# First layer's edge pass: TensorE issues the next quad's feature and query products ahead of the old quad's sums

### Which function is being tuned?

```python
q_dst = Q[dst] + rel_q[edge_type]
k_src = K[src] + rel_k[edge_type] + (time_emb @ Wt + bt)      # "times": feature product
v_src = V[src] + rel_v[edge_type]
euclid = sum(q_dst * k_src, per head) / sqrt(DH)              # "queries": Q[dst] by one-hot
m = _proj(_expmap(x, c), c)
man_dist = norm(m[src] - m[dst])                              # "points": m[src] - m[dst]
logits = alpha * euclid * decay - (1 - alpha) * hyp_beta * man_dist * decay
ex = exp(logits - seg_max[dst])
denom = segment_sum(ex, dst)                                  # "sums"
agg = segment_sum(v_src * ex, dst) / denom                    # "sums"
```

### What does the change do?

Before, TensorE's step c issued the sums of quad c-8, then all three products of quad c+1. After it, the step issues `p_t` and `p_q` of quad c+1, then the sums of quad c-8, then `p_m` of quad c+1. The instructions, their waits and their buffers are the same; the two transposes at the end of a step stay where they were.

```diff
@@ in edges0, TensorE's block @@
                     of = [held["blocks"][(c - 1) % 4 * QS + t if c else t] for t in range(QS)]
-                    r = c % RQ0 * QS
+                    held["of"] = of
                     pe.wait_ge(feat_in[c % 4], slot(i, c, 4, 16 * QS))
                     if i is not None or c >= 1:
                         pe.wait_ge(multiplied, nth0(i, c))
...
                     last.then_inc(queries, 1)
+
+                def point(i, c):
+                    of = held["of"]
+                    r = c % RQ0 * QS
                     pe.wait_ge(rows_in[c % RQ0], slot(i, c, RQ0, 16 * QS))
                     if i is not None or c >= 2:
                         pe.wait_ge(squared, nth0(i, c - 1))
...
                 def emit(i, c):
                     w = c - LAG0 - 1
+                    if live(i, c + 1):
+                        edge(i, c + 1)
                     if live(i, w):
                         pe.wait_ge(scaled, nth0(i, w + 1))
                         for h in range(2):
...
                             last.then_inc(sums, 1)
                     if live(i, c + 1):
-                        edge(i, c + 1)
+                        point(i, c + 1)
                     if c % LQ0 == 0 and live(i, c - LQ0):
...
                 edge(None, 0)
+                point(None, 0)
                 whole(pe, emit)
```

### What did one profiled run look like?

How to read it: one execution, slowest core, us unless ns; L and a number is a source line. 1 busy time by engine, 2 the same in 40 slices (tenths; PEclk the granted TensorE clock), 3 DMA queues, 4 the chain that set the end, 5 groups by cost and what they waited for, 6 DMA issues and landing times. The chain is left out here.

```text
span 3490.9 us, 61839 instructions
## 1 busy us (share of the span) xinstructions
PE 2534.2 (73%) x13376; PEld 1949.1 (56%) x13377; DVE 2522.9 (72%) x6098; ACT 1146.1 (33%) x3924; POOL 1842.2 (53%) x1849
## 2 busy tenths in 40 slices
PE   5997888888888878886368856667666777666253
PEld 3565666666666666664334436556665666656242
DVE  6434788888788878887555546777777877787568
ACT  1333454444545444453035521111111111111105
POOL 1001777677666776772000037777777777776012
PEclk8798999999999999997589988888888888888555
DMA  5276776566666665664000133333333333343301
GB/s 103 49 193 193 214 194 190 166 181 184 176 171 177 183 183 165 184 192 105 17 9 23 29 74 82 85 81 79 79 79 79 80 80 79 80 90 51 57 0 38
DMA packets 264753, 390.20 MB, mean 112 GB/s; under 512 B 80619, under 2 KB 179246, under 8 KB 260800
## 3 DMA queue, kind: packets, MB, share of 16 engines
q0 software_dynamic: 87584, 242.80, 27.3%
q1 hardware_dynamic: 164140, 138.87, 16.2%
q10 hardware_dynamic: 12788, 6.19, 0.7%
HBM read 346.60 MB, written 41.01 MB: 111 GB/s over the span
## 5 line engine op out<-in xcount | busy, mean ns | idle before, releaser
L1808 POOL DMA_INDIRECT pair<-d_table,e_idx x896 | 893.8, 998 | 728.8 <-ACT e_idx L1931 456.0
L1096 POOL DMA_INDIRECT pair<-d_table,e_idx x896 | 890.9, 994 | 374.6 <-issue 241.6
L1982 PE MATMUL e_p_x<-pair,iden 128*128 128x264 f32 x896 | 344.2, 472 | 242.4 <-DVE e_oht L1835 111.5
L1950 ACT COPY pair<-e_p_r 122x264 f32<-122x264 f32 x448 | 167.3, 378 | 866.2 <-PE e_p_r L2008 844.9
L1290 PE MATMUL e_p_t<-e_wbd,e_feat 128*128 128x512 f32 x448 | 255.6, 654 | 217.5 <-DVEq L1160 187.3
L2008 PE MATMUL e_p_r<-pair,e_oh 128*122 128x132 f32 x1792 | 285.1, 308 | 143.3 <-DVE pair L1864 143.3
L1984 PEld LDWEIGHTS e_p_x<-big,e_oht 128*128 128x128 f32 x1792 | 334.9, 231 | 46.7
L2008 PEld LDWEIGHTS e_p_r<-pair,e_oh 128*122 128x122 f32 x1792 | 250.7, 209 | 172.1 <-issue 148.9
L1984 PE MATMUL e_p_x<-big,e_oht 128*128 x1792 | 333.1, 318 | 0.0
L1294 PEld LDWEIGHTS e_p_q<-big,e_oht 128*128 128x128 f32 x1792 | 248.6, 201 | 115.5 <-issue 115.5
L1982 PEld LDWEIGHTS e_p_x<-pair,iden 128*128 128x128 f32 x896 | 163.5, 227 | 265.8 <-issue 144.9
(11 more groups left out here) (363 smaller groups left out, 4373.7 us busy)
## 6 DMA issues: line engine op xcount, KB each, us to landing
pair<-d_table,e_idx POOLq DMA_INDIRECT x1792
e_node<-d_node SPq DMA_DIRECT2D x112, 240.0 KB
e_node<-d_node SPq DMA_DIRECT2D x28, 960.0 KB
d_table<-tab_kmv SPq DMA_DIRECT2D x54, 360.0 KB
e_feat<-in_edge_attr SPq DMA_DIRECT2D x896, 16.0 KB
e_gate<-d_gate SPq DMA_DIRECT2D x448, 8.1 KB
d_decay<-pair SPq DMA_DIRECT2D x7, 512.0 KB, 4.8
e_decay<-d_decay SPq DMA_DIRECT2D x56, 64.0 KB
```

The lines of the kernel that those rows point to most:

```text
L1096: nc.gpsimd.indirect_dma_start(rows[:, c % RQ0 * QS + t, 0:3 * D], None, k.d_table0, bass.IndirectOffsetOnAxis(ap=idx[c // LQ0 % 3][:, c % ...
L1808: nc.gpsimd.indirect_dma_start(rows[:, r, :], None, k.d_table1, bass.IndirectOffsetOnAxis(ap=idx[c // LQ % 2][:, c % LQ * QS + t:c % LQ * ...
L1982: M(x[:, 2 * h:2 * h + 2, 0:W], k.iden[:, :], rows[:, r + 2 * h:r + 2 * h + 2, :], start=True, stop=False)
```

### What were the times without the change?

| | |
|---|---|
| time, median of 3 runs | 3479.26 us (3477.99 to 3490.55) |
| profiled execution, its own time | 3492.75 us |
| profiled execution, its span | 3490.9 us |
| busy in the span | PE 73%, PE weight load 56%, DVE 72%, POOL 53%, ACT 33% |
| mean granted TensorE clock | 0.861 |
| 800 to 1200 us (in the changed pass): busy | PE 334.50, DVE 329.74, POOL 274.03, ACT 191.88 us of 400 |
| 800 to 1200 us: granted clock | 0.95 |

### Did it help?

The edit cost 0.94% of the run time.

The changed kernel takes 3518.04 us, median of 10 runs (3498.39 to 3533.51), against 3481.89 us for the kernel before (10 runs, 3477.70 to 3493.52). The ratio is 1.0094, 95% interval 1.0068 to 1.0119, or about 33 us slower; the two medians themselves lie 36 us apart. Its profiled execution took 3513.43 us, its span is 3511.5 us (3490.9 before), its mean granted clock 0.866 (0.861 before). A single trace can't show how a kernel's times scatter from run to run, and part of that scatter lies outside the pass: VectorE's first key addition of the pass starts at 357.0 us in the trace before and at 348.2 us in the one after, ahead of anything that was changed. The pass itself, from VectorE's first key addition (L1151) to its last, takes 1254.9 us before and 1281.8 us after, 26.9 us more.

The account below looks back on a forecast made before the run. The prediction took VectorE to set the pace, with no gain from the earlier products. It added about 15 us for 14 loop-backs to 3479.3, giving 3494 us, likeliest within 0.5%; range 3479 to 3512 us.

Parts of the forecast that it names:

- TensorE's earlier products release nothing that VectorE lacks, so there is no gain: VectorE's first operation on a quad waits for no TensorE product; issuing p_t and p_q about 1 us earlier gains nothing.
- the eviction still fits, with 0.13 us to spare: Short quad: sums' eviction would end at 743.27 us, before VectorE's first addition for the old quad starts at 743.40.
- the way to a clear loss that the prediction named: Short quads' 0.13 us used up: 0.2 us in some 50 groups beside 1.3 us per loop-back, about 3508 us.
- Behind a return the eviction doesn't fit: Behind a loop-back: sums evicted at about 760.2 us against an addition at 759.07; VectorE loses about 1.1 us, 14 times.
- the start of the sums: Behind the loop-back worked out: sums would start at 758.32 us, after p_t takes 2.07 us, twice as long.
- the length of the sums: Behind the loop-back: sums would run about 1.5 us, as p_m does there (1.45), and be evicted 0.4 us later.
- the mis-sized term: Loss behind loop-backs: about 1.1 us at each of 14 returns, about 15 us or 0.4%.

### Why was the prediction wrong in size?

The main cause of the measured outcome: at each of the loop's 14 returns VectorE, which sets the pace, stalls some 6 us for nothing that the profile shows; TensorE idles for 5.6 to 6.4 us, its granted clock falls to 1.2 GHz, and behind the return it now runs two products before the old quad's sums. Their eviction comes after VectorE wants to add them, and VectorE loses 0.6 to 1.9 us each time, 21.8 us in all. The old order ran these sums ahead of the idle stretch, at the full clock. At the return where VectorE adds them from 759.07 us on, the trace of the kernel before has them evicted by 749.58 us:

```profile
748.07 1.09 PE L1314 MATMUL e_p_r<-pair,e_oh 128*122 128x136 f32 x8
...
748.90 0.68 ACT L1248 COPY e_bound<-e_p_r 122x272 f32<-122x272 f32 x2 [0.52 <-PE e_p_r L1314]
```

With the old order put back in the loop's first step alone (15 of 224 steps: the 14 behind a return and the loop's first entry) the kernel took 3485.78 us against 3484.05 for the kernel before; with the new order kept everywhere and TensorE fed six products that nobody reads through the return, 3484.67. Each of the two takes the loss away, so both the order and the low clock are needed for it. The same six products in the kernel before changed nothing (ratio 0.9993, 0.9970 to 1.0015), and with the new order in the loop's first step alone the kernel took 3501.63 us (ratio 1.0046, 1.0018 to 1.0075), with the same late evictions at all 14 returns.

Point by point:

- **TensorE's earlier products release nothing that VectorE lacks, so there is no gain: right.** In the trace of the kernel before, between 400 and 1500 us, VectorE never waited for either product. Its intervals from quad to quad, away from the returns, are 4.57, 5.33 and 5.8 us before the change and after it.
- **In the short quads (those that VectorE takes at the shortest interval, 4.57 us) the eviction still fits, with 0.13 us to spare: right.** In the changed kernel the one that was read had 0.15 us, and the short intervals stay at 4.57 us. With the new order in every step but the first of the loop, VectorE has no wait for the eviction between 400 and 1500 us. So the way to a clear loss that the prediction named, this room used up in some 50 groups, did not occur.
- **Behind a return the eviction doesn't fit: right in mechanism, and this is the step that was mis-sized.** The prediction took 1.1 us for each return, 15 us in all. The trace has (106.0 - 84.2) / 14 = 1.56 us on average, 21.8 us in all. In the fourth return, the one that was worked out, the start of the sums was hit: 3.58 us behind the feature product, 3.57 foretold. What failed was the length of the sums. It was borrowed from the point product that stood there before and took 1.45 us, because the clock rose while it ran (0.70 on average from 758 to 760 us); the sums took 2.02 us, wholly at the low clock (0.50 from 756 to 758 us). The eviction and VectorE's restart added 0.57 us instead of 0.4. Together 0.5 + 0.2 us, and 1.84 us lost instead of 1.1.
- **One return was taken for all 14.** The moment at which the clock rises wanders. In the trace of the kernel before, that same point product takes from 1.02 to 1.92 us over the 14 returns, 1.48 on average, so the 1.45 read at one of them was a fair middle; after the change the sums take 1.09 to 2.02, about 1.8 on average. The worst case was 1.86 us and came in 5 of 14 returns to within 0.02 us. Even the return with the sums at 1.09 us lost 0.58, because the two products ahead of them still took 2.07 and 1.53 us:

```profile
1179.28 2.07 PE L1290 MATMUL e_p_t<-e_wbd,e_feat 128*128 128x512 f32 x2 [5.74 <-DVEq L1160]
...
1181.15 1.53 PE L1294 MATMUL e_p_q<-big,e_oht 128*128 x8
...
1182.51 1.09 PE L1320 MATMUL e_p_r<-pair,e_oh 128*122 128x136 f32 x8
...
1183.34 0.68 ACT L1248 COPY e_bound<-e_p_r 122x272 f32<-122x272 f32 x2 [7.86 <-PE e_p_r L1320]
...
1184.17 0.30 DVE L1140 TENSOR_TENSOR big<-big,e_bound 120x136 f32 x1 [0.49 <-ACT e_bound L1248]
```

  The Trainium skill ("TensorE: Matmul & The Clock Gate", Part 1) says that the number of matmuls that run at the low clock differs between runs of one kernel. The trace shows a spread of the same kind between the returns of one run: 1.09 to 2.02 us for the same sums.
- **The range ended too low, and for this the mis-sized term is not enough.** The range stopped at 3512 us; the median was 3518.04. With 21.8 us in place of 15 the sum would have been 3479.3 + 21.8 = 3501 us, inside the range. Of the 33 us in that set of runs, 21.8 are the intervals behind the returns and about 5 lie elsewhere in the pass of the trace (26.9 in all), 3.9 of them in longer stalls of VectorE at the returns themselves (148.7 against 144.7 us in the 14, each counted from one key addition to the next). Those 3.9 us aren't explained: a second trace of the changed kernel has 147.0, and the kernel with the old order in the first step, which loses no time, 145.7. A second set of runs of the changed kernel on another chip gave 21.7 us, ratio 1.0062 (1.0035 to 1.0089) after 1.0094 (1.0068 to 1.0119). So 22 us are shown, and the cause of the rest of the first set's 33 us stays open. It may be scatter: the start of the pass alone moved between 333.6 and 357.0 us in seven traces, ahead of anything that the kernels differ in.

### What carries over to other kernels?

When work is moved behind other work on an engine with slack, look for its deadline at the consumer that sets the pace, and check it at the worst place of the loop: the first step behind a return, where TensorE here came out of an idle stretch at the low clock and its products took up to twice as long. A step's length is not to be borrowed from another operation that stood in the same place, if the clock rose during it; take all of the stretch at the low clock as the upper bound (here 1.9 us a return, 26 us in all), and read the length at every return rather than at one: the operation that is to be moved there may take longer than the one that stood there, on average too (1.8 us against 1.48). A move that is harmless in 209 of 224 steps can still cost the whole difference in the other 15, so the loop's first step may be treated by itself: with the old order kept in it alone, the loss was gone.

### What did the runs show of the hardware?

- VectorE idles 5.8 to 6.8 us at a return of its loop, against 1.48 us before a quad where it only loads the registers; by the difference, an estimate, some 4.5 us are the return. TensorE's low clock behind it is a second effect of the same return, and one that the old order hid: there VectorE's interval is 6.01 us at the low clock, and 6.01 to 6.02 us where six idle products held the clock up (6.24 once).
- Behind 5.6 us of idle time TensorE's granted clock was 0.50, and it stayed there through 756 to 758 us, although TensorE had worked without a gap since 752.71 us (a mean of 0.78 in 758 to 760 us). At another return of the same execution it rose while the second product ran (1.53 us, against 1.92 wholly at the low clock).
- About 4 us of idle products in that gap held it at 1.00 at all 14 returns of the changed kernel. In the kernel before, the same products held it at 11 of 14, and at three it fell during the query product: a remedy of this kind is to be read at every return.
